# Adjacency build of a graph network: key patterns in runs of four tiles, and out-degrees added by GpSimd instead of TensorE

## The diff under test

The key patterns lie in memory as four chunks of [98 columns, 4 tiles] instead of [98 columns, 16 tiles], so a product's key columns lie 8 bytes apart instead of 32; VectorE still makes them with one instruction per batch, from a new constant `iota_key`. The identity products are gone: GpSimd adds each group's 784 columns (bf16) to one of two float32 rows of sums in SBUF, in turn, and ScalarE may overwrite a slot of `a_buf` only when its add is done. GpSimd issues the gather of a later block after the last add of a block. VectorE sums both rows at the end.

```diff
-        keys = sb("key_hot_buf", [P, 2, z.PCOLS, TILES], BF16)
+        keys = sb("key_hot_buf", [P, 2, TILES // RUN, z.PCOLS, RUN], BF16)
-        degree = ctx.enter_context(nc.psum_tensor("degree", [P, BANK], F32))
+        degree = sb("degree_sums", [P, 2, 2 * z.KEYS], F32)
...
# VectorE
-                        v.tensor_tensor(keys[:, n % 2, :, :], m.iota_low[:, 0:z.PCOLS, :],
-                                        bcast(m.build_key[:, at], 1, [P, z.PCOLS, TILES]), ALU.is_equal).then_inc(hots, 1)
-                    v.wait_ge(deg_made, 1)
+                        shape = [P, TILES // RUN, z.PCOLS, RUN]
+                        v.tensor_tensor(keys[:, n % 2, :, :, :], bcast(m.iota_key[:, :, :], 1, shape),
+                                        bcast(m.build_key[:, at].rearrange("p (c j) -> p c j", j=RUN), 2, shape),
+                                        ALU.is_equal).then_inc(hots, 1)
+                    v.wait_ge(added, groups + 1)
...
# TensorE
-                            mm = t.matmul(bank[g % 2][:, p // 4, col:col + z.PCOLS], low[:, k, :, j], keys[:, k, :, j],
+                            mm = t.matmul(bank[g % 2][:, p // 4, col:col + z.PCOLS], low[:, k, :, j], keys[:, k, j // RUN, :, j % RUN],
                                           start=True, stop=True)
                         mm.then_inc(group_made, 1)
-                        if g >= 1:
-                            t.wait_ge(copied, g)
-                            degrees_of(g - 1)
...
# ScalarE
+                        if b >= 1:
+                            a.wait_ge(added, g - per_block + 2)
...
# GpSimd
-                    for b in range(GOT, z.NB):
-                        g.wait_ge(fields_turned, b - GOT + 1)
-                        g.nop(nofuse=True)
-                        gather_pairs(g, z, m, d, b)
+                    g.memset(degree[:, :, :], 0.0).then_inc(added, 1)
+                    for n in range(groups):
+                        g.wait_ge(copied, n + 1)
+                        g.wait_ge(added, max(n, 1))
+                        g.tensor_tensor(degree[:, n % 2, :], degree[:, n % 2, :], a_buf[:, n % per_block, :],
+                                        ALU.add).then_inc(added, 1)
+                        b = n // per_block + GOT
+                        if n % per_block == per_block - 1 and b < z.NB:
+                            g.wait_ge(fields_turned, b - GOT + 1)
+                            g.nop(nofuse=True)
+                            gather_pairs(g, z, m, d, b)
```

More of the change, by code:

```diff
@@ L180, in patterns_for_all @@
     g.iota(m.iota_pair[:, :], pattern=[[z.KEYS, 2], [1, z.NB], [z.NB, z.R]], base=0, channel_multiplier=0, **small)
+    g.iota(m.iota_key[:, :, :], pattern=[[1, z.PCOLS], [0, RUN]], base=0, channel_multiplier=0, **small)
     g.iota(m.iota_low[:, :, :], pattern=[[1, P], [0, TILES]], base=0, channel_multiplier=0, **small).then_inc(made, 1)
@@ L439 @@
 TILES = 16
+RUN = 4
 GROUP_PAIRS = 8
@@ L449, in build @@
     stored = [sem(f"half_stored{i}") for i in range(2)]
-    deg_made, step = sem("degrees_made"), sem("build_step")
+    added, step = sem("degrees_added"), sem("build_step")
     groups, per_block = z.PAIRS // GROUP_PAIRS, z.PB // GROUP_PAIRS
@@ L480, in _ @@
                                         bcast(m.pair_low[:, at], 1, [P, P, TILES]), ALU.is_equal)
-                        v.tensor_tensor(keys[:, n % 2, :, :], m.iota_low[:, 0:z.PCOLS, :],
-                                        bcast(m.build_key[:, at], 1, [P, z.PCOLS, TILES]), ALU.is_equal).then_inc(hots, 1)
-                    v.wait_ge(deg_made, 1)
-                    v.tensor_reduce(m.deg_out[:, :], degree[:, 0:z.KEYS].rearrange("p (g s) -> p s g", g=GROUP),
+                        shape = [P, TILES // RUN, z.PCOLS, RUN]
[3 more added lines that the diff above has]
+                    v.wait_ge(added, groups + 1)
+                    v.tensor_reduce(m.deg_out[:, :], degree[:, :, :].rearrange("p k (g s) -> p s (k g)", s=z.NB),
                                     X, ALU.add).then_inc(step, 1)
@@ L508, in turn_fields @@
                         mm.then_inc(fields_turned, 1)
[L510 to L515, removed]
                     for b in range(AHEAD):
@@ L526, in _ @@
                             col = p % 4 * z.PCOLS
-                            mm = t.matmul(bank[g % 2][:, p // 4, col:col + z.PCOLS], low[:, k, :, j], keys[:, k, :, j],
+                            mm = t.matmul(bank[g % 2][:, p // 4, col:col + z.PCOLS], low[:, k, :, j], keys[:, k, j // RUN, :, j % RUN],
                                           start=True, stop=True)
                         mm.then_inc(group_made, 1)
-                        if g >= 1:
-                            t.wait_ge(copied, g)
-                            degrees_of(g - 1)
                         if g % per_block == per_block // 2 and g // per_block + AHEAD < z.NB:
                             turn_fields(g // per_block + AHEAD)
-                    t.wait_ge(copied, groups)
-                    degrees_of(groups - 1).then_inc(deg_made, 1)
             @block.scalar
@@ L1527, in program @@
         m.iota_low = sb("iota_low", [P, P, TILES], BF16)
+        m.iota_key = sb("iota_key", [P, z.PCOLS, RUN], BF16)
         m.pair_off = sb("pair_offsets", [1, 2, 2 * z.PB], F32)
```

## What the kernel has to compute

```python
deg_out = jnp.clip(jax.ops.segment_sum(ones, src, num_segments=n_nodes), 1.0)
deg_in = jnp.clip(jax.ops.segment_sum(ones, dst, num_segments=n_nodes), 1.0)
norm = jax.lax.rsqrt(deg_out[src] * deg_in[dst])
...
msg = (h_src @ W1 + h_src * h_dst @ W2) * norm[:, None]
agg = jax.ops.segment_sum(msg, dst, num_segments=n_nodes)
```

## Baseline

| What | Before |
|---|---|
| time, median of three runs | 2971.91 us |
| profiled execution: its time / its span | 2973.22 us / 2971.2 us |
| busy: PE, PEld, DVE, ACT, POOL | 2791.0, 2180.1, 1489.3, 1423.1, 981.9 us |
| 300 to 900 us (three windows of 200): PE busy | 200.00 of 200 us in each |
| the same: DVE busy | 89.44, 87.93, 84.45 us |
| the same: ACT busy | 72.03, 69.89, 69.17 us |
| the same: POOL busy | 9.92, 9.02, 7.22 us |
| the same: granted TensorE clock | 0.50 |
| last product for the degrees starts | 1051.23 us |

### Profiler output for the unedited kernel

How to read it: one execution, slowest core, us unless ns; L and a number is a source line. 1 busy time by engine, 2 the same in 40 slices (tenths; PEclk the granted TensorE clock), 3 DMA queues, 4 the chain that set the end, 5 groups by cost and what they waited for, 6 DMA issues and landing times. The chain is left out here.

```text
span 2971.2 us, 60846 instructions
## 1 busy us (share of the span) xinstructions
PE 2791.0 (94%) x22392; PEld 2180.1 (73%) x22392; DVE 1489.3 (50%) x3017; ACT 1423.1 (48%) x2078; POOL 981.9 (33%) x959
## 2 busy tenths in 40 slices
PE   1599999999999989979998989999999999999998
PEld 1476667677777779979985367777777777777777
DVE  6644444444444421140016466666666666666664
ACT  0133333333333320020002378888888888888885
POOL 2000000000000000000000067777777777777771
PEclk9555555555555589969995589999999999999997
DMA  3122222222221279939971622111111111111111
GB/s 98 42 93 92 93 93 92 91 84 90 82 90 76 87 291 363 364 119 359 362 283 58 260 68 50 49 50 49 49 50 49 50 49 50 49 50 49 50 49 36
DMA packets 75745, 334.67 MB, mean 113 GB/s; under 512 B 26422, under 2 KB 28742, under 8 KB 63014
## 3 DMA queue, kind: packets, MB, share of 16 engines
q1 hardware_dynamic: 41610, 268.14, 23.2%
q0 software_dynamic: 31024, 63.60, 8.4%
q10 hardware_dynamic: 3036, 1.93, 0.3%
HBM read 225.22 MB, written 108.38 MB: 112 GB/s over the span
## 5 line engine op out<-in xcount | busy, mean ns | idle before, releaser
L1276 POOL DMA_INDIRECT gathered_rows<-relation_rows,row_index x896 | 925.2, 1033 | 1137.9 <-issue 1137.9
L527 PE MATMUL pair<-key_hot_buf,low_hot_buf 128*128 128x98 bf16 x3136 | 652.2, 367 | 0.9 <-DVE key_hot_buf L481 0.9
L527 PEld LDWEIGHTS pair<-key_hot_buf,low_hot_buf 128*128 128x128 bf16 x3136 | 471.8, 152 | 204.7 <-issue 90.2
L561 ACT CAST a_buf<-pair 128x784 bf16<-128x784 f32 x392 | 318.3, 812 | 608.2 <-PE pair L527 608.2
L479 DVE TENSOR_TENSOR low_hot_buf<-iota_low,pair_low 128x2048 bf16<-128x2048 bf16 x196 | 240.1, 1225 | 524.5 <-PE pair L527 520.7
L1393 PE MATMUL pair_bank<-general_hot_relation,src_index 128*128 128x392 bf16 x1824 | 473.6, 342 | 10.8 <-DVE general_hot_relation L1301 10.1
L824 PE MATMUL sums<-parts,a_in 128*128 128x193 bf16 x4802 | 427.5, 250 | 32.2 <-DMA a_in<-adjacency 31.2
L824 PEld LDWEIGHTS sums<-parts,a_in 128*128 128x128 bf16 x4802 | 419.5, 142 | 40.8 <-DMA a_in<-adjacency 20.6
L1211 ACT CAST pair_fields<-pair_bank 128x784 f16<-128x784 f32 x456 | 337.6, 816 | 146.1 <-PE pair_bank L1393 146.1
L1211 ACT CAST s<-pair_bank 128x784 f16<-128x784 f32 x456 | 337.6, 816 | 75.2 <-PE pair_bank L1393 75.2
L1211 ACT CAST unit_a<-pair_bank 128x784 f16<-128x784 f32 x456 | 332.1, 816 | 0.0
(11 more groups left out here) (202 smaller groups left out, 2878.1 us busy)
## 6 DMA issues: line engine op xcount, KB each, us to landing
a_in<-adjacency SPq DMA_DIRECT2D x98, 1568.0 KB, 8.4
adjacency<-a_buf SPq DMA_DIRECT2D x98, 784.0 KB, 3.3
relation_rows<-tab SPq DMA_DIRECT2D x7, 2048.0 KB, 6.6
gathered_rows<-relation_rows,row_index POOLq DMA_INDIRECT x896
relation_rows<-tab SPq DMA_DIRECT2D x7, 1536.0 KB, 5.3
edge_fields<-edge_field SPq DMA_DIRECT2D x1, 2352.0 KB, 10.9
out<-s SPq DMA_DIRECT2D x1, 1536.0 KB
pair_fields<-edge_fields,pair_row POOLq DMA_INDIRECT x49, 2.7
```

The lines of the kernel that those rows point to most:

```text
L527: mm = t.matmul(bank[g % 2][:, p // 4, col:col + z.PCOLS], low[:, k, :, j], keys[:, k, :, j], start=True, stop=True)
L561: a.copy(a_buf[:, q, :].rearrange("p (c k) -> p c k", c=2), bank[g % 2][:, :, 0:z.KEYS]).then_inc(copied, 1)
L1276: g.indirect_dma_start(rows[:, k, j, :], None, table, bass.IndirectOffsetOnAxis(ap=m.row_index[:, at:at + 1], axis=0)).then_inc(rows_in[k] ...
```

## Measured

Change in run time: +1.7%.

The kernel takes 3022.41 us instead of 2971.03 us (medians of four runs each): 1.0169 times as long, 95% interval 1.0151 to 1.0186. It is slower, as forecast, but by 51 us and not by 174.

The account below looks back on a forecast made before the run. TensorE bounds the build before; afterwards GpSimd's adds and VectorE's patterns take turns: 1.7 + 0.1 + 1.1 = 2.9 us a group against 2.41, 190 us more over 392 groups. With some gaps hidden: 3145 us, range 2760 to 3230.

Parts of the forecast that it names:

- If the two engines take turns, the kernel gets slower: Build: GpSimd's adds and VectorE's patterns alternate, likeliest case, 190 us more, some gaps hidden; chance of slower 0.61.
- the cost of a group: Build, per group: add 1.7, gathers 0.1 and patterns 1.1 in turn, 2.9 us against 2.41 before.
- the third term: VectorE's two pattern instructions in the build, 1.23 + 0.97 us per two groups, added whole as 1.10 us a group.
- gaps that hide: Build: some gaps hidden when the engines take turns, lowering the forecast to 3145 us.
- its sum of 190: Whole build if the engines take turns: 392 groups x 0.49 us = 190 us more.
- break-even: Build: contention between adds and patterns at which the change neither gains nor loses, some 0.6 us a group.
- Denser key columns may shorten the products: Build, TensorE: pair products may fall below 1.49 us; without identity products, at most about 1.8 us a group.
- The prediction's other outcome: Build: adds and patterns side by side, about 1.85 us a group, 220 us less, 2755 us; chance of faster 0.37.

## Afterwards

### Why the prediction had the direction right and the size wrong

**The main cause of the measured outcome.** GpSimd's add of a group's 784 columns and VectorE's pattern instructions exclude each other, so the build runs at the pace of one add plus one pattern instruction per group: 2.52 us ((1098 - 112) us over 392 groups) instead of 2.40 ((1052 - 112) over 392). That makes 46 us, all of the 45.8 us by which the two profiled executions differ; the medians of the runs differ by 51. TensorE, which the change relieved, no longer mattered: its idle time before pair products rose from 0.9 to 515.2 us.

**"If the two engines take turns, the kernel gets slower": right, and shown.** Beside the adds, the low pattern rose from 1225 to 2575 ns on average and the key pattern from 969 to 2232 ns; the add took 2363 ns, and 1677 ns when the patterns were left out. The two meet in VectorE's second operand: with that operand in PSUM the add took 1683 ns and the kernel 2827 us; with the same float32 numbers in SBUF, 3143 ns and 3389 us. In the Trainium skill, "SBUF — State Buffer", section "Who interferes with whom", a VectorE instruction with two SBUF inputs contends with a GpSimd instruction that reads SBUF, because its second input comes through a read interface that both use; this pair of runs agrees, 563 us apart. The same page, section "SBUF: two separate sides", says that whichever of the two starts first has the ports for its whole instruction and the other fully blocks; here some 0.13 to 0.16 us of each meeting of an add and a pattern were still shared, as follows.

**The size: the cost of a group, 2.9 us in the prediction, 2.52 measured.** It was put together as 1.7 for the add, 0.1 for gathers and 1.10 for the patterns. The first two were nearly right: with the patterns left out, an add took 1.68 us and a group, gathers included, 1.75 ((799.4 - 112.3) over 392). What failed is the third term, the durations of the patterns added whole: with them the aggregation began 299 us later than without, 0.76 us a group and not 1.10. For gaps that hide, the prediction took 16 us off its sum of 190; 0.34 us a group is some 130 us.

Two things in the trace make up the difference. Beside the adds VectorE starts its instructions 2.64 and 2.35 us apart, where the durations of add and pattern alone make 1.65 + 1.22 = 2.87 and 1.65 + 0.97 = 2.62: a meeting costs 0.23 to 0.27 us less than the sum. About half of that was never a cost, because the durations in the profile run a little into the next instruction of the same engine: adds without company follow each other every 1.63 us, and patterns start 1.14 and 0.88 us apart. The other half, 0.13 to 0.16 us, is work that the two engines do at the same time. And not every pattern meets an add: one that ran while GpSimd issued a gather took its old 1.21 us. How much each of the two makes in all was not measured apart.

The prediction put break-even at 0.6 us of contention a group; 0.76 is above it, so the sign held, but by little. The price of a group before was 2.40, and what is left is a small difference of two large sums: 0.1 us of 2.5, not 0.5. The stated range, 2760 to 3230 us, reached from engines side by side to full turns, so that 3022 lies in it says little for the sum.

**"Denser key columns may shorten the products": right, far too small, and hidden by the adds.** With the key layout alone, and the identity products kept, the kernel took 2555.95 us, 0.8601 times the time of before. Eight products fell from 1.49 to 0.74 us and the two identity products from 0.63 to 0.35, with the granted clock up from 0.50 to 0.95 in the build. The shorter pair products are the layout's own: with the whole change, at 0.50, eight of them span 0.93 us, and 0.92 with the layout alone; the shorter identity products come with the clock. Taken in this order, the layout first, the change holds a gain of 415 us and a loss of 466 us. With the adds alone the kernel took 3022.88 us, as long as with both: once GpSimd is the bound, a quicker TensorE is worth nothing.

**What the loss of 466 us is made of.** With the patterns left out beside the adds the aggregation began at 805.4 us; with the whole change at 1104.0; with the key layout and identity products at 639.5. So taking turns costs 299 us, and 166 us would be lost by the add's own pace even without it: 1.68 us plus 0.1 us for gathers, and a tail of one block, against 1.09 us of a group on TensorE plus its share of field turns. The prediction's other outcome, engines side by side at 1.85 us a group and 2755 us, had a nearly right number for its condition (2722 us measured without patterns), but the condition does not hold here.

**What stays open.** Why TensorE's clock rose with the denser key columns is not settled. TensorE was busy without a gap in both builds, 939.95 of 940.20 us at 0.50 before, and 519.90 of 520.20 us at 0.95 with the layout alone. The profile's busy time doesn't tell these two builds apart, and no run here took the clock by itself.

### What to carry to other kernels

Before moving work to GpSimd, look at what VectorE reads in that stage: with two operands in SBUF it takes turns with a GpSimd instruction that reads SBUF, and the two durations add up, less some 0.25 us a pair here. Work taken off the bounding engine is worth its price only up to the next bound, so compute that one first: here 1.68 us of add, alone, for 0.63 us of TensorE's time, or 0.35 at the higher clock level. A change of two parts should be tried part by part: this one hid a gain of 14% behind a loss that was a little larger.

### What the runs showed of the hardware that was not expected

GpSimd and VectorE did not always alternate. Three times in the kernel after (from 281.7, 443.8 and 605.8 us), an instruction of VectorE was held through a whole row of adds. The timeline of GpSimd alone, from 604 us:

```profile
604.03 1.46 POOL L435 DMA_INDIRECT pair_fields<-edge_fields,pair_row  x1 [0.15 <-POOL degree_sums L570]
605.51 13.04 POOL L570 TENSOR_TENSOR degree_sums<-degree_sums,a_buf 128x784 f32<-128x784 f32 x8
618.71 1.71 POOL L435 DMA_INDIRECT pair_fields<-edge_fields,pair_row  x1 [0.16 <-POOL degree_sums L570]
```

And VectorE alone, same stretch:

```profile
605.83 13.81 DVE L481 TENSOR_TENSOR low_hot_buf<-iota_low,pair_low 128x2048 bf16<-128x2048 bf16 x1 [1.12 <-PE pair L524]
619.56 0.96 DVE L484 TENSOR_TENSOR key_hot_buf<-iota_key,parts 128x1568 bf16<-128x1568 bf16 x1
```

Eight adds ran at 1.63 us each, and the pattern that started 0.32 us after the first of them ended only after the last, once GpSimd went on to a gather: 13.81 us for an instruction of 1.22.

The spacing of a product's moving columns set its pace: with key columns 32 bytes apart eight products took 1.49 us, 186 ns each, at a granted clock of 0.50; with columns 8 bytes apart, at the same granted clock, one product's own duration fell from 367 to 278 ns and the span of eight from 1.67 to 0.93 us. The higher clock did not shorten them further: at a granted clock of 0.93 eight span 0.92 us.
